# A graph attention layer and a mixture of experts on one core: the expert stage adds its results in the output tensor, with an index bound on the scatter

## The chip, the cores and the metric

The kernel runs on one core of a Trainium2 chip. The metric is the device time of one execution in microseconds (us), as the median of several runs. The engines are TensorE (PE for matmuls, PEld for weight loads), VectorE (DVE), ScalarE (ACT), GpSimd (POOL) and SyncE (SP); each has its own instruction stream, and they wait for each other through semaphores. A name with a q behind it (POOLq) stands for the sequencer of that engine. DMA transfers are issued from SyncE, ScalarE or GpSimd and run on 16 DMA engines; indirect ones (gather and scatter by a list of row numbers) are issued from GpSimd here.

## The reference

The input is x, 6250 rows (nodes) of 256 numbers, and a list of 106,250 edges. First comes a graph attention layer, then a mixture of experts, each on the normalised x and each added back to it:

```python
x = x + gnn(layernorm(x), edges, ...)            # this sum is called x2 in the kernel
x = x + ffn(layernorm(x)[None], ...)[0]

# ffn, for xf = layernorm(x2):
gate_logits = xf @ Wg + bg
top_w, top_i = jax.lax.top_k(gate_logits, 2)     # two of eight experts for each row
top_w = softmax(top_w)
w_dense = sum(one_hot(top_i, 8) * top_w[..., None], axis=1)
for e in range(8):
    h = gelu(xf @ W1[e] + b1[e])                 # 256 -> 1024
    out = out + w_dense[:, e:e+1] * (h @ W2[e] + b2[e])   # 1024 -> 256
```

All of it is in float32. The final result is x2 plus, for each of the 6250 rows, the two weighted results of its experts: 12,500 additions of a row of 256 numbers (1 KB).

## The kernel before

The program is a row of stages. Each stage is a block (nc.Block) in which the five engines run their own streams, and at its end all engines meet in a barrier: every engine executes a DRAIN, GpSimd collects them and then lets all of them go on. These instructions carry the line at which the stage's function opens: 135 for the node stage, 402 for the edge stage, 838 for the settle stage, 1384 for the expert stage, 1588 for the output stage.

**Node stage and edge stage.** They compute the products of the attention layer and walk over the edges in 832 tiles of 128; GpSimd gathers a tile's source rows with one indirect DMA (L561). The change does not touch them.

**Settle stage.** It works on 49 tiles of 128 nodes in nine groups. It normalises the attention result, adds x and has x2 in the buffer xr. SyncE stores x2 in the DRAM tensor `total` (called "summed" in the profile) at L1021, one DMA for each group, and waits for these stores at the end of its stream. Then the second normalisation is done, the two experts of each row are chosen, and GpSimd scatters each row to the two slots it gets in `slot_rows` (L990, 98 indirect DMAs). Beside its 256 numbers a row of `slot_rows` carries its two weights, its first expert and its node number. An expert's rows lie one after the other; behind the last one a full tile of padding rows is copied, so that the last tile of each expert is filled up. The node numbers of the padding rows are N, N+1, ... (up to N+127 in a tile), with N = 6250. Tiles that no expert needs read rows that are only padding.

**Expert stage** (L1382 to L1583). It runs over EXP_TILES = 105 tiles of 128 slots. That is the greatest number that 12,500 rows in eight experts can need. Buffers are double, b = i % 2. For tile i:

- SyncE loads the 128 rows in four DMAs (L1467) and the columns with weights and node numbers in one more (L1471).
- VectorE transposes the rows in blocks of 32 (L1515), copies the expert's W1 from the resident weights into w1s (L1531), and takes weights and node numbers out of `side` (L1502 to L1510).
- TensorE does 16 matmuls for the hidden layer (L1571) and then eight for the result of the tile before (L1558); the profile counts two records for each.
- ScalarE applies gelu (L1485).
- VectorE adds the second bias (yb, L1521) and multiplies by the gate (ys, L1524).
- GpSimd scatters the 128 result rows by node number into `total`, adding them there (L1455). Before it does, it waits until the scatter of the tile before has landed (L1454), because two tiles may add to the same node. Its stream is written out for all 105 tiles, the others' are loops.

VectorE waits for scatter i - 2 before it writes yb and ys of tile i (L1520), and TensorE waits for yb of the tile before last before it writes that half of psY. The padding rows' results are added too, in rows of `total` from N on, which has NRES = N + 256 rows for that.

**Output stage** (L1586 to L1605). Rows 0 to N-1 of `total` are copied to the output tensor `out` by two DMAs from DRAM to DRAM, one half issued from SyncE and one from ScalarE. SyncE waits for both.

Of the kernel before, what the change touches and what calls it, by code (L numbers as in the profile page):

```python
# [8 lines left out]
ALU = mybir.AluOpType  # L9
# [3 lines left out]
P = 128  # L13
N = 6250
D = 256
# [22 lines left out]
XR = D + 4  # L38
EXP_TILES = (2 * N + E * (P - 1)) // P
assert EXP_TILES % 2 == 1 and EXP_TILES <= SLOT_TILES  # L40
NRES = N + 2 * P
CAP = 6400
assert CAP >= N + P
FILL = 2
# [65 lines left out]
def make_identity(nc, pool, ident, sem):  # L110

    nc.gpsimd.memset(ident[:, :], 0.0).then_inc(sem, 1)
    pool.wait_ge(sem, 1)
    nc.gpsimd.affine_select(out=ident[:, :], in_=ident[:, :], compare_op=ALU.not_equal, fill=1.0,
                            base=0, pattern=[[-1, P]], channel_multiplier=1).then_inc(sem, 1)
# [1266 lines left out]
def expert_stage(nc, slot_rows, total, tile_expert, tile_expert_f, tile_row, w1, b1, w2, b2, weights):  # L1382

    with ExitStack() as ctx:
# [3 lines left out]
        def sem(name):  # L1388
            return ctx.enter_context(nc.semaphore(name))
# [35 lines left out]
        y_added = [sem(f"y_added{b}") for b in range(2)]  # L1425
        block = ctx.enter_context(nc.Block())
# [18 lines left out]
        @block.gpsimd  # L1445
        def _(pool):
            make_identity(nc, pool, ident, ident_made)

            for i in range(EXP_TILES):
                b = i % 2  # L1450
                pool.wait_ge(y_done, i + 1)

                if i > 0:
                    pool.wait_ge(y_added[1 - b], 16 * ((i + 1) // 2))  # L1454
                nc.gpsimd.indirect_dma_start(total, bass.IndirectOffsetOnAxis(node[:, b, :], 0), ys[:, b, :], None,  # L1455
                                             compute_op=ALU.add).then_inc(y_added[b], 16)
            pool.wait_ge(y_added[0], 16 * (EXP_TILES // 2 + 1))
            pool.wait_ge(y_added[1], 16 * (EXP_TILES // 2))

# [123 lines left out]
            down(EXP_TILES - 1, 0, EXP_TILES // 2)  # L1583


def output_stage(nc, total, out):  # L1586

    with ExitStack() as ctx:
        written = ctx.enter_context(nc.semaphore("written"))
        block = ctx.enter_context(nc.Block())  # L1590
        ROWS = N * D // P // 2

        def half(n):
            flat = total[0:N, :].rearrange("n d -> (n d)").rearrange("(s p c) -> s p c", s=2, p=P)
            to = out.rearrange("n d -> (n d)").rearrange("(s p c) -> s p c", s=2, p=P)
            return to[n], flat[n]

        @block.sync
        def _(sp):
            sp.dma_start(*half(0)).then_inc(written, 16)  # L1600
            sp.wait_ge(written, 32)

        @block.scalar
        def _(act):
            act.dma_start(*half(1)).then_inc(written, 16)  # L1605


def build(nc, x, srcT, dstT, dst_prev, firsts, lasts, W, a_src, a_dst, gamma, beta, Wg, bg, W1, b1, W2, b2, out):
    def dram(name, shape):
        return nc.dram_tensor(name, shape, F32, kind="Internal").ap()  # L1610

    table = dram("table", (N, ROW))
    sdst = nc.dram_tensor("sdst", (NPAD, PARTS * H), BF16, kind="Internal").ap()
    total = dram("summed", (NRES, D))
    slot_rows = dram("slot_rows", (E * CAP + FILL * P, XR))
    blank_rows = dram("blank_rows", (FILL * P, XR))

    with ExitStack() as kept:
        def sb(name, shape, dt=F32):
            return kept.enter_context(nc.sbuf_tensor(name, shape, dt))  # L1620

        mvx = sb("mvx", [P, NTILE, 2])
        stdx = sb("stdx", [P, NTILE])
        tile_expert = sb("tile_expert", [P, SLOT_TILES], I32)
        tile_expert_f = sb("tile_expert_f", [P, SLOT_TILES])
        tile_row = sb("tile_row", [P, SLOT_TILES], I32)
        weights = kept.enter_context(nc.semaphore("weights"))
        node_stage(nc, x, W, a_src, a_dst, table, sdst, mvx, stdx)

        region = sb("region", [P, 3 * NPAD + W1_SIZE])  # L1630
        acc = region[:, 0:3 * NPAD].rearrange("p (n k) -> p k n", k=3)
        spare = region[:, 3 * NPAD:]
        w1 = spare.rearrange("p (k n) -> p k n", k=KD)
        w2 = region[:, 0:W2_SIZE].rearrange("p (m n) -> p m n", m=KF)
        edge_stage(nc, table, sdst, srcT, dstT, dst_prev, firsts, lasts, acc, spare, slot_rows, blank_rows)
        settle_stage(nc, acc, mvx, stdx, x, gamma, beta, Wg, bg, W1, W2, w1, w2, weights, slot_rows, blank_rows, total,
                     tile_expert, tile_expert_f, tile_row)
        expert_stage(nc, slot_rows, total, tile_expert, tile_expert_f, tile_row, w1, b1, w2, b2, weights)
        output_stage(nc, total, out)


# [32 lines left out]
```

## Time and profile before

| | us |
|---|---|
| median of 3 runs | 2270.13 |
| lowest and highest | 2267.78, 2270.26 |
| the profiled execution itself | 2268.62 |
| its span, from the first instruction to the last | 2265.9 |
| TensorE busy in the span | 1903.9 (84%) |
| VectorE busy | 1397.3 (62%) |
| GpSimd busy | 1098.2 (48%) |
| ScalarE busy | 1078.6 (48%) |
| DMA traffic | 216.66 MB |

The page of the profile cuts the span into 40 equal slices of 56.6 us; a digit is the busy share of a slice in tenths. The node stage lies in the first two slices, the edge stage reaches to 1209 us, the settle stage to 1482 us, the expert stage to 2243.7 us, and the output stage is the rest. Busy times count the engines' own work; DRAIN, semaphore and DMA-issuing instructions are the sequencers' and stand in the view of a source line with a q behind the engine. The time to landing of a DMA is counted from the start of its issue.

### The profile page before, as it was taken

Reading aid. Unit: us, or ns where it says so; the run is one execution under the profiler, and the core shown is the slowest. Engines: PE = TensorE matmul, PEld = TensorE weight load, DVE = VectorE, ACT = ScalarE, POOL = GpSimd, SP = SyncE. Lnnn points to the kernel's source line nnn. Section 1 sums busy time; section 2 is a strip of 40 time slices with the busy share of each in tenths; the row PEclk is TensorE's granted clock in tenths of the full one; section 3 lists DMA queues with packets and bytes.
Section 4 is the critical chain, followed back from the end, with each engine's and each line's share of the span. In section 5 each row is a group of like instructions: output and inputs, shape, how many; then the busy total and the mean of one; then the engine's idle time right before and its main releaser. Section 6 shows DMA issues by size and latency. Waiting matters only on the chain. (4 is left out here: it accounts for less than half of the span.)

```text
span 2265.9 us, 52640 instructions
## 1 busy us (share of the span) xinstructions
PE 1903.9 (84%) x13107; PEld 1513.0 (67%) x13108; DVE 1397.3 (62%) x4829; ACT 1078.6 (48%) x2373; POOL 1098.2 (48%) x1130
## 2 busy tenths in 40 slices
PE   6468998998999999889985455269999999999993
PEld 5346666666666666666653344269999999999993
DVE  5257777777777777777776998524444444444441
ACT  3346666665665666666654555223333333333331
POOL 1377777777777777777750245612222222222221
PEclk9779999999999999999996555589999999999997
DMA  5444444444444444444436754322222222222224
GB/s 171 124 117 115 113 114 111 115 115 111 116 110 112 114 109 116 114 111 112 112 89 141 197 181 145 114 46 38 38 38 38 37 37 38 37 37 37 37 37 127
DMA packets 316110, 216.66 MB, mean 96 GB/s; under 512 B 229373, under 2 KB 283241, under 8 KB 315677
## 3 DMA queue, kind: packets, MB, share of 16 engines
q0 software_dynamic: 60144, 139.29, 25.3%
q1 hardware_dynamic: 249089, 65.61, 14.6%
q10 hardware_dynamic: 6828, 11.21, 1.5%
q8 instruction: 16, 0.26, 0.1%
q14 instruction: 33, 0.27, 0.0%
HBM read 175.35 MB, written 48.07 MB: 99 GB/s over the span
## 5 line engine op out<-in xcount | busy, mean ns | idle before, releaser
L561 POOL DMA_INDIRECT region<-table,idx x832 | 809.1, 973 | 273.6 <-issue 222.9
L625 ACT COPY region<-psA 128x384 f32 x832 | 566.9, 681 | 371.9 <-DVE tmp L759 304.6
L823 PE MATMUL psA<-region 128*128 128x129 f32 x3328 | 608.5, 308 | 2.0 <-DVE region L749 1.8
L823 PEld LDWEIGHTS psA<-region 128*128 128x128 f32 x3328 | 461.7, 201 | 68.7 <-issue 30.9
L1485 ACT ACTIVATE hT<-psH_x,b1T 128x128 f32<-128x128 f32 x840 | 239.3, 368 | 489.9 <-PE psH_x L1571 489.9
L1455 POOL DMA_INDIRECT summed<-ys,node x105 | 163.5, 1557 | 588.9 <-DVE ys L1524 588.9
L1571 PEld LDWEIGHTS psH_x<-xT_x,w1s 128*128 128x128 f32 x3360 | 393.4, 193 | 12.0 <-issue 6.7
L1571 PE MATMUL psH_x<-xT_x,w1s 128*128 128x128 f32 x3360 | 394.0, 276 | 6.5 <-DVE w1s L1531 6.5
L1558 PE MATMUL psY<-region,hT 128*128 x1680 | 380.1, 379 | 0.7 <-DVE yb L1521 0.7
L1558 PEld LDWEIGHTS psY<-region,hT 128*128 128x128 f32 x1680 | 311.2, 190 | 39.0 <-issue 1.1
L823 PE MATMUL psA<-region,Eb 128*8 128x129 f32 x1664 | 333.8, 284 | 0.0
L749 DVE TENSOR_TENSOR region<-region,psE 128x1024 f32<-128x1024 f32 x208 | 251.0, 1207 | 1.8
L766 DVE TENSOR_TENSOR psA<-psA,tmp 128x6 f32<-128x6 f32 x832 | 138.8, 167 | 103.8 <-PE psA L823 75.1
L1515 DVE STREAM_TRANSPOSE xT_x<-xs 128x256 f32<-128x256 f32 x105 | 46.7, 445 | 223.2 <-DMA side<-slot_rows 129.3
L990 POOL DMA_INDIRECT slot_rows<-xall,pos x98 | 105.1, 1072 | 149.9 <-DVE pos L1261 122.7
L1531 DVE COPY w1s<-region 128x2048 f32 x105 | 128.8, 1226 | 45.7 <-issue 45.7
L823 PEld LDWEIGHTS psA<-region,Eb 128*8 128x8 f32 x1664 | 80.8, 87 | 107.4 <-issue 13.9
L759 DVE TENSOR_TENSOR tmp<-psA,XK 128x6 f32<-128x6 f32 x832 | 136.5, 164 | 22.4 <-DVE psA L766 0.3
L678 DVE TENSOR_TENSOR region<-iota_f,rel 128x512 f32<-128x512 f32 x208 | 143.3, 690 | 5.5 <-issue 3.7
L1521 DVE TENSOR_TENSOR yb<-psY,b2b 128x256 f32<-128x256 f32 x105 | 44.5, 424 | 157.1 <-PE psY L1558 157.1
L601 ACT COPY ST<-psS 128x512 bf16<-128x512 bf16 x208 | 122.2, 587 | 40.2 <-PE psS L782 36.2
L782 PE MATMUL psS<-ident_b,region 128*128 128x128 bf16 x832 | 84.3, 225 | 31.7 <-DVE region L678 30.1
(212 smaller groups left out, 1583.9 us busy)
## 6 DMA issues: line engine op xcount, KB each, us to landing
region<-in_ffn_W SPq DMA_DIRECT2D x16, 1024.0 KB, 17.1
xs<-slot_rows SPq DMA_DIRECT2D x420, 32.0 KB, 1.8
sdw<-sdst SPq DMA_DIRECT2D x832, 6.0 KB
region<-table,idx POOLq DMA_INDIRECT x832
xr<-in_x SPq DMA_DIRECT2D x8, 768.0 KB, 6.6
summed<-xr SPq DMA_DIRECT2D x8, 768.0 KB, 4.7
table<-row SPq DMA_DIRECT2D x5, 924.0 KB
xt<-in_x ACTq DMA_DIRECT2D x5, 896.0 KB, 10.0
```

The costliest lines, as they stand in the source:

```text
L561: nc.gpsimd.indirect_dma_start(G[:, b, t, :], None, table, bass.IndirectOffsetOnAxis(idx[:, b, t:t + 1], 0)).then_inc(gathered[b], 16)
L625: nc.scalar.copy(acc[:, :, bass.ds(values[0][t % QT], P)], columns(t)[:, :, 0:P]).then_inc(acc_copied, 1)
L678: nc.vector.tensor_tensor(S[:, b, c * QT:(c + 1) * QT, 0:P], iota_f[:, 0:1, :].broadcast_to([P, QT, P]), rel[:, q][:, :, None].broadcast_t ...
L749: nc.vector.tensor_tensor(rows, rows, psE[:, c * QT * H:(c + 1) * QT * H].rearrange("p (t h) -> p t h", t=QT) [:, :, :, None].broadcast_to ...
L759: nc.vector.tensor_tensor(tmp[:, :, :], columns(t + SLOTS - 1)[:, :, P:P + 1].broadcast_to([P, 3, 2]), XK[:, b, t, :, :], ALU.mult).then_i ...
L766: nc.vector.tensor_tensor(ends, ends, tmp[:, :, :], ALU.add).then_inc(carried, 1)
L823: last = nc.tensor.matmul(out, lhs, S[:, b, t, :], start=True, stop=True)
L1455: nc.gpsimd.indirect_dma_start(total, bass.IndirectOffsetOnAxis(node[:, b, :], 0), ys[:, b, :], None, compute_op=ALU.add).then_inc(y_added ...
L1485: done = nc.scalar.activation(hT[:, b, m, :], psH[:, b, n, (m - n * MH) * P:(m - n * MH + 1) * P], ACT.Gelu, bias=b1T[:, bass.ds(e * KF + ...
L1531: nc.vector.tensor_copy(w1s[:, b, :, :], w1[:, :, bass.ds(e * FF, FF)]).then_inc(w1_placed, 1)
L1558: done = nc.tensor.matmul(psY[:, b, 0:D], hT[:, b, m, :], w2[:, m, bass.ds(e * D, D)], start=(m == 0), stop=(m == KF - 1))
L1571: done = nc.tensor.matmul(psH[:, b, n, (m - n * MH) * P:(m - n * MH + 1) * P], w1s[:, b, k, m * P:(m + 1) * P], turned[:, k, :, :], start= ...
```

## The change

`total` is no longer a tensor of its own: the settle stage stores x2 in `out`, and the expert stage scatters and adds there. The scatter gets `bounds_check=N - 1, oob_is_err=False`: a row whose number is greater than N - 1 is skipped without an error, since `out` has only N rows and the padding rows' numbers begin at N. The output stage and the function that builds it are gone, and with them NRES. Waits and semaphores of the other stages are the same.

```diff
--- before.py
+++ after.py
@@ -38,7 +38,6 @@
 XR = D + 4
 EXP_TILES = (2 * N + E * (P - 1)) // P
 assert EXP_TILES % 2 == 1 and EXP_TILES <= SLOT_TILES
-NRES = N + 2 * P
 CAP = 6400
 assert CAP >= N + P
 FILL = 2
@@ -1453,7 +1452,7 @@
                 if i > 0:
                     pool.wait_ge(y_added[1 - b], 16 * ((i + 1) // 2))
                 nc.gpsimd.indirect_dma_start(total, bass.IndirectOffsetOnAxis(node[:, b, :], 0), ys[:, b, :], None,
-                                             compute_op=ALU.add).then_inc(y_added[b], 16)
+                                             bounds_check=N - 1, oob_is_err=False, compute_op=ALU.add).then_inc(y_added[b], 16)
             pool.wait_ge(y_added[0], 16 * (EXP_TILES // 2 + 1))
             pool.wait_ge(y_added[1], 16 * (EXP_TILES // 2))
 
@@ -1583,35 +1582,12 @@
             down(EXP_TILES - 1, 0, EXP_TILES // 2)
 
 
-def output_stage(nc, total, out):
-
-    with ExitStack() as ctx:
-        written = ctx.enter_context(nc.semaphore("written"))
-        block = ctx.enter_context(nc.Block())
-        ROWS = N * D // P // 2
-
-        def half(n):
-            flat = total[0:N, :].rearrange("n d -> (n d)").rearrange("(s p c) -> s p c", s=2, p=P)
-            to = out.rearrange("n d -> (n d)").rearrange("(s p c) -> s p c", s=2, p=P)
-            return to[n], flat[n]
-
-        @block.sync
-        def _(sp):
-            sp.dma_start(*half(0)).then_inc(written, 16)
-            sp.wait_ge(written, 32)
-
-        @block.scalar
-        def _(act):
-            act.dma_start(*half(1)).then_inc(written, 16)
-
-
 def build(nc, x, srcT, dstT, dst_prev, firsts, lasts, W, a_src, a_dst, gamma, beta, Wg, bg, W1, b1, W2, b2, out):
     def dram(name, shape):
         return nc.dram_tensor(name, shape, F32, kind="Internal").ap()
 
     table = dram("table", (N, ROW))
     sdst = nc.dram_tensor("sdst", (NPAD, PARTS * H), BF16, kind="Internal").ap()
-    total = dram("summed", (NRES, D))
     slot_rows = dram("slot_rows", (E * CAP + FILL * P, XR))
     blank_rows = dram("blank_rows", (FILL * P, XR))
 
@@ -1633,10 +1609,9 @@
         w1 = spare.rearrange("p (k n) -> p k n", k=KD)
         w2 = region[:, 0:W2_SIZE].rearrange("p (m n) -> p m n", m=KF)
         edge_stage(nc, table, sdst, srcT, dstT, dst_prev, firsts, lasts, acc, spare, slot_rows, blank_rows)
-        settle_stage(nc, acc, mvx, stdx, x, gamma, beta, Wg, bg, W1, W2, w1, w2, weights, slot_rows, blank_rows, total,
+        settle_stage(nc, acc, mvx, stdx, x, gamma, beta, Wg, bg, W1, W2, w1, w2, weights, slot_rows, blank_rows, out,
                      tile_expert, tile_expert_f, tile_row)
-        expert_stage(nc, slot_rows, total, tile_expert, tile_expert_f, tile_row, w1, b1, w2, b2, weights)
-        output_stage(nc, total, out)
+        expert_stage(nc, slot_rows, out, tile_expert, tile_expert_f, tile_row, w1, b1, w2, b2, weights)
 
 
 # ---- launch: one core; inputs and outputs as the reference has them ----
```

## Rows read from the trace of the kernel before

**Rows 1.** The page: the slices' rows of TensorE and of the DMA engines.
```profile
PE   6468998998999999889985455269999999999993
...
GB/s 171 124 117 115 113 114 111 115 115 111 116 110 112 114 109 116 114 111 112 112 89 141 197 181 145 114 46 38 38 38 38 37 37 38 37 37 37 37 37 127
```

**Rows 2.** Table of stretches: us, busy PE, PEld, DVE, ACT, POOL (instructions); clock; DMA share, GB/s.
```profile
1505.00:2233.40 728.40, 726.41 (x4951) 682.76 (x4949) 318.89 (x932) 234.88 (x824) 161.89 (x104) 1.00 0.28 37
2226.00:2237.20 11.20, 5.41 (x24) 4.10 (x22) 2.20 (x9) 0.00 (x0) 3.13 (x2) 0.94 0.21 24
2237.20:2243.70 6.50, 0.00 (x0) 0.00 (x0) 0.00 (x0) 0.00 (x0) 0.00 (x0) 0.50 0.00 0
2243.70:2266.00 22.30, 0.00 (x0) 0.00 (x0) 0.00 (x0) 0.00 (x0) 0.00 (x0) 0.50 0.86 287
```

**Rows 3.** The chain of waits from 2229 us: start, us, what.
```profile
2232.72 0.02 POOLq L1454
...
2233.43 1.57 POOL summed L1455
```

**Rows 4.** DMA issues from 2226 us: line, queue, count, KB, us to landing.
```profile
out<-summed SPq DMA_DIRECT2D x1, 3125.0 KB, 19.9
out<-summed ACTq DMA_DIRECT2D x1, 3125.0 KB, 21.7
```

**Rows 5.** Instructions of L1384, expert stage's exit: min/median/max ns, first and last start us.
```profile
L1384 POOLq DRAIN  x1: 6207/6207/6207, 2237.3 to 2237.3; - x1
...
L1384 PEldq EVENT_SEMAPHORE  x1: 51/51/51, 2243.7 to 2243.7; - x1
```

**Rows 6.** Instructions of L1588, the exit of the output stage.
```profile
L1588 POOLq DRAIN  x1: 46/46/46, 2243.7 to 2243.7; - x1
...
L1588 SPq COMPARE_BRANCH  x1: 38/38/38, 2265.5 to 2265.5; - x1
...
L1588 PEldq EVENT_SEMAPHORE  x1: 51/51/51, 2265.8 to 2265.8; - x1
```

**Rows 7.** Timeline of the tail: start us, us, instruction, idle time before it.
```profile
2232.80 0.35 DVE L1524 TENSOR_SCALAR ys<-yb,gate 128x256 f32<-128x256 f32 x1
2233.43 1.57 POOL L1455 DMA_INDIRECT summed<-ys,node  x1 [2.87 <-DVE ys L1524]
...
2243.78 0.58 ACTq L1605 DMA_DIRECT2D out<-summed  x1
```

**Rows 8.** Instructions of L838, the exit of the settle stage.
```profile
L838 SPq DRAIN  x1: 7/7/7, 1464.9 to 1464.9; - x1
...
L838 POOLq DRAIN  x1: 8065/8065/8065, 1473.7 to 1473.7; - x1
```

**Rows 9.** Instructions of L402, the exit of the edge stage.
```profile
L402 POOLq DRAIN  x1: 11057/11057/11057, 1170.3 to 1170.3; - x1
```

**Rows 10.** Instructions of L561, the gathers of the edge stage.
```profile
L561 POOL DMA_INDIRECT region<-table,idx x832: 940/946/3490, 99.7 to 1175.6; - x167
```

**Rows 11.** Stores of x2, L1021: us to landing.
```profile
DMA to landing us min/median/max: 3.9/4.7/13.8
```

**Rows 12.** Instructions of L1455, the scatter with addition.
```profile
L1455 POOL DMA_INDIRECT summed<-ys,node x105: 1555/1555/1646, 1505.3 to 2233.4; - x105
...
DMA to landing us min/median/max: 3.5/3.8/5.3
```

**Rows 13.** Instructions of L990, the plain scatters of the settle stage.
```profile
L990 POOL DMA_INDIRECT slot_rows<-xall,pos x98: 967/972/1582, 1280.4 to 1466.1; - x98
...
DMA to landing us min/median/max: 2.4/2.6/7.4
```

**Rows 14.** Timeline of one tile of the expert stage.
```profile
2208.01 1.55 POOL L1455 DMA_INDIRECT summed<-ys,node  x1 [5.57 <-DVE ys L1524]
...
2211.35 1.23 DVE L1531 COPY w1s<-region 128x2048 f32 x1 [0.42 <-issue]
...
2214.95 1.56 POOL L1455 DMA_INDIRECT summed<-ys,node  x1 [5.38 <-DVE ys L1524]
```

## The prediction

> **What bounds the kernel now.** I read the page first: from slice 27 on TensorE is at 9 tenths in every slice, until the last slice drops to 3 tenths while the GB/s row jumps from 37 to 127 [rows 1]. The table of stretches takes that apart. From 1505 to 2233.4 us TensorE is busy 726 of 728 us. From 2237.2 to 2243.7 no engine and no DMA is busy, and from 2243.7 to the end only DMAs are, at 287 GB/s [rows 2]. So the tiles of the expert stage are bound by TensorE, and behind them lies a serial end of 28.7 us, which is where this change acts. The chain of waits is a trap here: its last piece is the scatter at 2233.43 us [rows 3], since it goes back from the last engine instruction and not from the last landing; neither the idle 6.5 us nor the copy is in it. The list of DMA issues has the copy: two halves of 3,125 KB, 19.9 and 21.7 us to landing [rows 4]. The sequencers' rows of the two stages fill in the rest. At the exit of the expert stage (L1384) a DRAIN of GpSimd starts at 2237.3 and lasts 6207 ns; the barrier's last event is at 2243.7 for 51 ns [rows 5]. At the exit of the output stage (L1588) SyncE is released at 2265.5 by the copy, and the barrier's last event is at 2265.8, again for 51 ns [rows 6].
>
> **The output stage goes.** It has nothing beside it: the copy starts at 2243.78, right behind the barrier [rows 7], and the end follows its landing. What vanishes is the stretch from one barrier's last event to the other's: 2265.8 - 2243.7 = 22.1 us. The copy's 21.7 plus 0.4 for the wait and the barrier gives the same. What does not vanish is the DRAIN of 6.2 us: it belongs to the exit of the expert stage, which stays and becomes the end of the program. Taking everything behind the last scatter's landing (28.7 us) would be the easy overestimate.
>
> Does the DRAIN keep its length? The settle stage's is 8065 ns [rows 8]; the edge stage's is 11057 ns from 1170.3 [rows 9], of which 6.3 us lie beside the last gathers (the last starts at 1175.6 and takes 0.95 [rows 10]), so 4.8 alone; the output stage's own, with nothing issued by GpSimd since the last, is 46 ns [rows 6]. What it waits for no row shows. I take 6.2, the row of the same exit, with 4.8 and 8.1 as ends: -1.4 to +1.9 us.
>
> **x2 goes to the output.** The nine stores of L1021 only change their destination. They land after 4.7 us in the median [rows 11], and SyncE, which waits for them at the end of the settle stage, is done at 1464.9 while GpSimd's DRAIN holds that barrier until 1481.8 [rows 8]. Cover is 17 us: at nothing, also if `out` took twice as long to write.
>
> **The scatter-add gets a bound and another destination.** Each of the 105 takes GpSimd 1555 ns and lands 3.8 us from its start [rows 12]. No indirect DMA of the trace has a bound. The nearest rows are the plain scatters, 972 ns and 2.6 us to landing [rows 13], so that the addition is a feature worth 0.58 us of GpSimd. Call the price of bound and destination together x, per scatter. From below, a check could spare work on skipped rows until the instruction is as short as a plain one, x = -0.6. From above, the work could be done twice, x = +1.6. I take 0, nearest to the row of the same instruction. A register that is loaded with the bound has GpSimd's idle 5.4 to 5.6 us before each scatter as cover [rows 14]: nothing.
>
> Within the stage any x up to 2.9 us is hidden. From 1505.3 [rows 12] to the second last scatter at 2229.0 there are 103 tiles, 7.03 us each. A scatter waits until the one before it has landed (L1454) and then for ys. Its own cycle is 3.8 us to landing and 0.3 from the release to the start (ys ends at 2233.15, the scatter starts at 2233.43 [rows 7]), together 4.1 us; cover is TensorE's work on a tile. Queued behind GpSimd's wait are only the next scatters, and behind those VectorE's yb two tiles later.
>
> Uncovered is the tail. The last scatter was free to go at 2232.72 [rows 3] and waited for ys until 2233.15, 0.4 us of room, so a positive x costs x at the last scatter and x - 0.4 at the one before it: 2.8 us for x = 1.6, nothing for x = 0.
>
> The last scatters are special. 105 tiles hold 13,440 rows for 12,500 used ones. Routing the inputs as the reference does fills 101 tiles, so the last four scatters carry only padding, and with the bound they move no row. Before, the last one had landed by 2237.2, where the idle stretch begins [rows 2], 3.8 us after its start. Plain scatters land at the earliest 2.4 us from the start, 1.4 after their 0.97 us of GpSimd [rows 13]; with 1.55 us of GpSimd that would be 3.0, a gain of 0.8. The ends are no gain, and a landing together with the instruction's end, 2.2 us. I take 0.4.
>
> **Sum.** The profiled execution took 2268.6 us around a span of 2265.9; the 2.7 us outside it stay. 22.1 + 0.4 = 22.5 less: span 2243.4, execution 2246.1. The median of the three runs is 2270.1, 1.5 above the profiled one, and the time is compared with it: 2270.1 - 22.5 = **2247.6 us**. The forecast's own range: the DRAIN -1.4 to +1.9, x up to +2.8, the empty scatters -1.8 to +0.4, and the three runs are spread over 2.5 us; not all at once, 2243.5 to 2252.
>
> **Rivals.**
> 1. *Part of it comes back at the exit.* The bounded scatter is dear in the tail (+2.8) and the DRAIN goes to 8.1 (+1.9). For it: the DRAIN differs by 2 to 3 us from exit to exit, its cause unseen. Against: it is the same exit behind the same number of DMAs. Time 2247.6 + 4.7 = 2252.3.
> 2. *The scatter becomes the bound of the expert stage: slower.* GpSimd looks at 128 indices by itself, or the addition lands later in `out`, and the cycle of 4.1 + x passes 7.03. From x = 2.9 on each of 102 tiles grows by x - 2.9. With 5.7 us lost in the tail the 22.1 are used up at x = 2.9 + (22.1 - 5.7)/102 = 3.06, a DMA_INDIRECT of 4.6 us instead of 1.56. At x = 3.5 the time is 2270 - 22 + 6.6 + 61 = 2316. For it: among the gathers of L561 one took 3490 ns beside a median of 946 [rows 10], so such an instruction can be stretched. Against: the 105 scatters are alike (1555/1555/1646), and x would be five times the price of the addition. The point may lie lower. A scatter's work ends at 2209.56, and VectorE's copy of w1s begins at 2211.35 for 1.23 us [rows 14]; if that copy held up the scatter's work, an x over 1.8 would bring 1.2 more, and the cycle 4.1 + 1.8 + 1.2 = 7.1 is over the tile. Then slower begins near x = 2. I give 0.03 to the higher point and 0.01 to the lower.
> 3. *The program does not get shorter:* a wait or transfer comes with the other kind of tensor, or the moved buffers slow gathers and loads by as much. Time 2266 to 2270. For it no row speaks. Against: the exit behind the copy took 0.4 us, with no further transfer.
>
> On that lower point the Trainium skill has a rule. SBUF — State Buffer, section Who interferes with whom: VectorE in a two-port mode and GpSimd shut each other out of SBUF for a whole instruction, and GpSimd cannot write the descriptors of its DMAs meanwhile. By it nothing of the sum changes while x is under 1.8, and it speaks for the lower point beyond. The trace does not decide it: scatter and copy never meet in it.
>
> **How the numbers follow.** Forecast 0.84, rival 1 0.09, rival 2 0.04, rival 3 0.03. A measurement of this kernel can tell about 0.2%, 4.5 us, from no change. Forecast and rival 1 are faster by more than that, 0.93; the same 0.03 (rival 3); slower 0.04 (rival 2). The range goes from the lower end of the forecast's own, 2243.5, over rival 1 to 2253; rivals 2 and 3 and some error in the bounds are left out.
>
> **What would show it.** Right: no issue out<-summed; the last engine row is a scatter near 2233.4; the DRAIN of L1384, about 6.2 us, is the last thing before the barrier, whose last event is at 2243 to 2244; tiles are 7.03 us apart as before. A step is wrong if DMA_INDIRECT at the scatter's line is far from 1.56 us, if its landing is far from 3.8 (3.0 to 3.8 for the last), or if the DRAIN is outside 4.8 to 8.1. Idle time of VectorE before yb that ends with the scatter's landing would be rival 2. The whole is wrong if the span is outside 2239 to 2249.

## The result, and the profile after

Timed on the same chip, in four runs each, the changed kernel takes 2247.68 us (2247.1 to 2248.09) and the kernel before 2268.95 us (2267.75 to 2270.26): ratio 0.9906 (0.9889 to 0.9923), 21.3 us less. Forecast were 2247.6 us and 22.5 less. That the two times agree to 0.1 us is luck: the kernel before came out 1.2 us below the 2270.1 that the forecast started from, and the saving is 1.2 us smaller than forecast. The profiled execution took 2247.9 us around a span of 2245.9; forecast were 2246.1 and 2243.4.

The page of the changed kernel, TensorE's slices and the DMA engines': the last slice is at 7 tenths and moves 17 GB/s, where it had 3 tenths and 127 GB/s [rows 1]. The 7 and not 9 is the tail, some 11 us behind the last matmul.

```profile
PE   6469898998998998999996454339999999999997
...
GB/s 172 125 116 115 111 114 113 111 114 110 116 115 109 112 112 115 113 110 115 109 111 94 218 160 158 122 72 38 37 38 37 36 36 37 38 37 38 38 38 17
```

The stretches of the expert stage (columns as in [rows 2]). The fourth stretch of [rows 2], 22.3 us at 287 GB/s, has no successor; the idle one stays, 6.6 us for 6.5.

```profile
1505.00:2236.00 731.00, 729.06 (x4968) 685.52 (x4966) 312.27 (x934) 234.91 (x824) 161.85 (x104) 1.00 0.26 36
2236.00:2239.30 3.30, 0.00 (x0) 0.00 (x0) 0.00 (x0) 0.00 (x0) 1.57 (x1) 0.81 0.02 0
2239.30:2245.90 6.60, 0.00 (x0) 0.00 (x0) 0.00 (x0) 0.00 (x0) 0.00 (x0) 0.50 0.00 0
```

Line numbers are one lower than before: the scatter is L1454. It answers to [rows 12]. The median is the same to the nanosecond, and there is a row that before did not have: GpSimd's sequencer moves the bound into a register, once for each scatter.

```profile
L1454 POOLq MOVE  x105: 29/29/29, 1507.7 to 2235.8; - x105
L1454 POOL DMA_INDIRECT out<-ys,node x105: 1555/1555/1647, 1508.5 to 2236.6; - x105
...
DMA to landing us min/median/max: 2.7/3.9/4.2
```

The same view for the destination `out` from 2200 us on, which holds the last six scatters. The minimum and the median are both 2.7: the last four scatters, which have only padding, land a microsecond earlier than the others.

```profile
L1454 POOL DMA_INDIRECT out<-ys,node x6: 1555/1555/1573, 2204.0 to 2236.6; - x6
...
DMA to landing us min/median/max: 2.7/2.7/4.1
```

The timeline of the tail, to be laid beside [rows 7]. Before, the scatter started 0.28 us after the end of ys; now ys ends at 2235.80 and the scatter starts at 2236.58, 0.78 us later.

```profile
2235.45 0.35 DVE L1523 TENSOR_SCALAR ys<-yb,gate 128x256 f32<-128x256 f32 x1
2236.58 1.57 POOL L1454 DMA_INDIRECT out<-ys,node  x1 [2.87 <-DVE ys L1523]
```

The chain of waits has what lies between (start, us, what). The move at 2235.84 stands where the wait for ys ends, and half a microsecond of issue follows it. In [rows 3] the row of the same line is at 2232.72, where the landing of the scatter before released GpSimd, and that was ahead of the end of ys.

```profile
2235.84 0.03 POOLq L1454
2235.86 0.51 issue
2236.37 0.02 POOLq L1457
2236.39 0.19 issue
2236.58 1.57 POOL out L1454
```

The exit of the expert stage, L1383, answers to [rows 5]: GpSimd is released at 2239.3 by the last landing, its DRAIN takes 6207 ns again, and behind the barrier's last event there is nothing.

```profile
L1383 POOLq COMPARE_BRANCH  x1: 41/41/41, 2239.3 to 2239.3; - x1
L1383 POOLq DRAIN  x1: 6207/6207/6207, 2239.5 to 2239.5; - x1
...
L1383 PEldq EVENT_SEMAPHORE  x1: 51/51/51, 2245.9 to 2245.9; - x1
```

**Where the span's 20.0 us come from.** The output stage is 22.1 less. From the end of the last ys to the barrier it was 10.6 us (2233.15 to 2243.7) and is 10.1 (2235.80 to 2245.9): 0.5 less. That is 22.6, close to the forecast. But the last ys ends 2.65 us later than before. The exits of the two stages ahead show most of it:

```profile
L401 PEldq EVENT_SEMAPHORE  x1: 51/51/51, 1212.3 to 1212.3; - x1
```

```profile
L837 PEldq EVENT_SEMAPHORE  x1: 51/51/51, 1484.2 to 1484.2; - x1
```

Before, these events were at 1209.5 and 1482.0. So 2.8 us arose before the change touches anything, and 0.6 of it was gone after the settle stage. Two more profiles of the same changed kernel, below, have the edge stage 2.1 and 2.9 us shorter than this one, so most of it is a difference from execution to execution. Over all profiles of this document the edge stage is 1118.9 to 1119.6 us long in the three kernels that keep `total`, and 1116.9 to 1122.7 us in the eleven that do not; a microsecond from the tensors' new places is neither shown nor excluded by that.

### The profile page after: what moved, and what is told of

Its sections match the earlier page's. It is cut to its first block and busy times, and to the rows that moved or that the text cites. A ratio compares the mean times of both kernels' runs of the same rounds, so it can differ in the third digit from the quotient of the medians.

```text
span 2245.9 us, 52731 instructions
## 1 busy us (share of the span) xinstructions
PE 1903.4 (85%) x13107; PEld 1513.2 (67%) x13108; DVE 1391.3 (62%) x4829; ACT 1078.7 (48%) x2373; POOL 1101.4 (49%) x1130
## 5 line engine op out<-in xcount | busy, mean ns | idle before, releaser
L1454 POOL DMA_INDIRECT out<-ys,node x105 | 163.4, 1556 | 589.8 <-DVE ys L1523 583.5
## 6 DMA issues: line engine op xcount, KB each, us to landing
xt<-in_x ACTq DMA_DIRECT2D x5, 896.0 KB, 10.1
```

## Experiments

All were timed against the kernel before on the same chip; intervals are of the ratio to it.

**The changed kernel again**, measured two more times, as the yardstick for the others.

> The changed kernel once more, as a second profile and for a narrower interval. The first profile has 22.1 us less for the output stage, 1.0 less for the last landing (2.7 instead of 3.7 us), 0.5 more between ys and the scatter, and 3.6 us more in the edge stage, which the change does not touch. Theory 1 (the edge stage's length is chance of its 832 gathers): in this profile the edge stage differs again, anywhere from 1118 to 1123 us, and the median is 2246 to 2248. Theory 2 (the buffers' new places slow the gathers for good): 1122 to 1123 again. Under both the expert stage's DRAIN is 6.2 us and its last four scatters land after 2.7 us.

> The changed kernel a third time, on the same chip and with the same runs of before, to set the kernel with the additional DRAINs beside it: 2245 to 2248, ratio 0.989 to 0.991, with the expert stage 761.5 us and its DRAIN 6207 ns again.

Measured: 2245.66 us against 2268.14, ratio 0.9899 (0.9883 to 0.9915), and 2245.42 against 2266.32, ratio 0.9912 (0.9896 to 0.9927). With the first, three comparisons give 21.3, 22.5 and 20.9 us less. Spans of the profiles are 2241.3 and 2243.8, where the first had 2245.9. The DRAIN is 6207 ns in both; the third's expert stage took 762.9 us, where 761.5 was expected. Seventeen runs of the kernel before, on the first of these chips, lie between 2261.7 and 2273.8: one execution says little about 2 us.

**The output stage alone taken away**; `total` stays, the scatter has no bound, and `out` is not written at all.

```diff
-        output_stage(nc, total, out)
```

> One part alone: the kernel before without its output stage. x2 and the sums stay in the tensor of their own, with padding rows and no bound; out is not written, that is the part left out. Theory 1: the whole gain of the change is this stage, so 22.1 us less than before, plus up to 0.7 us that the changed kernel also saves outside the span: 2246 to 2247. The last scatter starts 0.3 us after ys and lands after 3.7 us, the DRAIN stays 6.2 us and ends the program. Rival: the DRAIN of the expert stage's exit is short or long depending on whether a stage follows; then it is not 6.2 and the time is off by the same amount. Theory 2 of the first run would show here as an edge stage as short as before (1119 us).

Measured: 2248.55 us, ratio 0.9914 (0.9898 to 0.9929), 19.6 less than before, DRAIN 6207 ns as before. The interval is 16.1 to 23.1 us less, so it holds the 22.1; the median is 1.5 us above the 2246 to 2247 that was expected. The removed stage carries the result by itself. What is left for the other edits is 2.9 us by the medians; by the tails of the traces it is 0.5 (1.0 - 0.5, next two experiments). The intervals of the two ratios overlap, and no trace shows where the rest would come from: it stays open.

**The bound alone**, with `total` and the output stage kept.

```diff
-                                             compute_op=ALU.add).then_inc(y_added[b], 16)
+                                             bounds_check=N - 1, oob_is_err=False, compute_op=ALU.add).then_inc(y_added[b], 16)
```

> The other part alone: the kernel before, with the index bound on the scatter, and the copy kept. Expected from the changed kernel's trace: the register move takes over the wait for ys, and the scatter starts 0.75 us after ys instead of 0.27, so 0.5 us more at the last scatter; empty scatters land after 2.7 instead of 3.7 us, 1.0 less; together 0.5 us less, 2268 to 2269, not to be told from before. Rival: the bound costs GpSimd work for each scatter in the long run; then yb waits for landings and the time grows by 100 times the excess over 2.9 us.

Measured: 2268.40 us, ratio 1.0001 (0.9992 to 1.0011). Its scatters take 1555 ns. In the timeline of its tail ys ends at 2235.16 and the scatter starts 0.76 us later; that scatter lands after 2.7 us. Both effects of the tail belong to the bound, not to the destination.

```profile
2234.81 0.35 DVE L1524 TENSOR_SCALAR ys<-yb,gate 128x256 f32<-128x256 f32 x1
2235.92 1.57 POOL L1455 DMA_INDIRECT summed<-ys,node  x1 [2.87 <-DVE ys L1524]
```

**The bound in a register that is loaded once.**

```diff
+            regs = nc.alloc_registers("bound", [mybir.EngineType.Pool])
+            nc.regs_mov(regs, N - 1)
+            bound = nc.snap(regs, min_val=N - 1, max_val=N)
             for i in range(EXP_TILES):
...
-                                             bounds_check=N - 1, oob_is_err=False, ...
+                                             bounds_check=bound, oob_is_err=False, ...
```

> The changed kernel with the bound kept in a register that is loaded once ahead of the 105 scatters, so that no register move stands between the wait for ys and the scatter. If the 0.5 us behind ys come from the move that carries the wait (theory), the scatter starts 0.27 us after ys again, the expert stage is 0.5 us shorter than the changed kernel's 761.6 and the rest is the same; the time is 0.5 us less, under what a measurement can tell. Rival: the bounded instruction itself is decoded more slowly; then 0.75 us stay.

Measured: 2246.18 us, ratio 0.9901 (0.9886 to 0.9916); against the changed kernel on this chip (2245.66) a difference cannot be told. The trace can tell it. The row of the moves is gone, and in the timeline the scatter starts 0.28 us after ys (2235.83), as in the kernel before:

```profile
2235.48 0.35 DVE L1525 TENSOR_SCALAR ys<-yb,gate 128x256 f32<-128x256 f32 x1
2236.11 1.57 POOL L1456 DMA_INDIRECT out<-ys,node  x1 [2.87 <-DVE ys L1525]
```

So the 0.5 us was the move: the chain shows the wait for ys ending at it, and the scatter still to be issued behind it; the scatter of this kernel is bounded too and starts as early as one without a bound, so it isn't the bounded instruction that is slow to start.

**How dear may a scatter be?** This is rival 2's point. The changed kernel, with three memsets of 128x512 on GpSimd, one after the other, between the waits and the scatter (some 2 us), and the same with six (some 4 us).

```diff
+                for k in range(3):        # 6 in the second kernel
+                    nc.gpsimd.memset(dump[:, :], 0.0).then_inc(held, 1)
+                    pool.wait_ge(held, 3 * i + k + 1)
                 nc.gpsimd.indirect_dma_start(total, ...
```

> The changed kernel with three memsets of 128x512 on GpSimd between the waits and each scatter, each waiting for the one before: x of about 2.0 us more per scatter. By the prediction's cycle (landing 3.9, hand-over up to 0.75, x 2.0: 6.7 of the tile's 7.03 us) the tiles stay 7.03 us apart and only the tail grows, by 2.0 to 3.0 us: 2248 to 2249 beside 2245.7. The scatter's 1.55 us of work now reach into VectorE's copy of w1s. Rival (the lower point): the two hold each other up; then DMA_INDIRECT or the copy is longer than 1.56 or 1.23 us by up to 1.2, and with the cycle over 7.03 the time rises by 20 us or more.

> The same with six memsets, x of about 4.0 us. By the prediction's cycle a scatter now needs 3.9 + 4.0 + 0.3 to 0.75 = 8.2 to 8.7 us, over the tile's 7.03, so the tiles follow the scatter and about 102 of them grow by 1.2 to 1.7: 120 to 170 us more than the changed kernel, 2366 to 2416, with VectorE's yb waiting for a landing. Rival: the cycle has more slack than was worked out, for instance since the waits overlap over two buffers; then it grows by less than 60 us.

Measured with three: 2259.56 us, ratio 0.9958 (0.9941 to 0.9974), 14 us above the changed kernel's 2245.5 of its two other measurements, where a scatter with nothing in its way would have cost some 2 to 3. The instructions of the scatter's line, and the waits from 1515 to 2230 us (waiting engine, for what: us in total, times, longest):

```profile
L1459 POOL DMA_INDIRECT out<-ys,node x105: 1568/2343/2498, 1508.0 to 2247.3; - x105
...
DMA to landing us min/median/max: 2.7/4.5/4.8
```

```profile
POOL dump L1457 <- DMA out<-ys,node: 232.1, 100, 2.6
...
DVE node L1506 <- DMA out<-ys,node: 94.3, 99, 1.3
```

The timeline of one of its tiles:

```profile
1906.58 2.36 POOL L1459 DMA_INDIRECT out<-ys,node  x1 [0.78 <-POOL dump L1457]
...
1907.63 1.23 DVE L1535 COPY w1s<-region 128x2048 f32 x1 [0.42 <-issue]
...
1911.31 1.69 POOL L1457 MEMSET dump<- 128x512 f32 x3 [2.37 <-DMA out<-ys,node]
...
1913.78 2.36 POOL L1459 DMA_INDIRECT out<-ys,node  x1 [0.78 <-POOL dump L1457]
```

The delayed scatter runs from 1906.58 and would have ended at 1908.14; VectorE's copy of w1s comes in at 1907.63 and goes to 1908.86, and the scatter ends at 1908.94, 0.8 us late. Then 4.73 us from its start to the next memset, 1.69 of memsets and 0.78 to the next scatter are 7.20, more than a tile's 7.03: the scatter's cycle has become the bound, and VectorE waits for its landing in nearly every tile. Over the stage the starts of the scatters are 7.13 us apart (from 1508.0 to 2242.0 for 103 tiles) instead of 7.03; that is 10 of the 14 us, and some 2.6 more lie in the tail. The copy itself kept its 1.23 us, in 101 of the 105 tiles. In each of the 102 tiles where the two meet, the scatter ends 0.08 to 0.12 us behind the copy's end, whenever it began.

The Trainium skill's rule, SBUF — State Buffer, section Who interferes with whom, has VectorE in a two-port mode and GpSimd's writing of descriptors shut each other out, the one that comes first holding the other up for its whole instruction. This trace agrees in part: the scatter is held up beside the copy, but it had come first, the copy didn't wait for it, and of the 1.23 us of copy 0.8 are lost. Here the measurement decides.

Measured with six: 2401.35 us, ratio 1.0574 (1.0555 to 1.0594), some 156 us above the changed kernel and inside the 120 to 170 that the cycle gave. Starts of the scatters are 8.46 us apart ((2393.1 - 1512.9) / 104). Here the scatter begins some 0.5 us before the end of the copy and takes 1.96 us in the median, 0.4 more than alone. About 1 us into the scatter VectorE's ys begins, and it is longer too; it takes 0.35 us in all other kernels:

```profile
L1459 POOL DMA_INDIRECT out<-ys,node x105: 1568/1957/2109, 1512.9 to 2393.1; - x105
```

```profile
L1528 DVE TENSOR_SCALAR ys<-yb,gate x105: 352/593/602, 1508.2 to 2384.4; 128x256 f32<-128x256 f32 x105
```

**Does the DRAIN wait for the landing?** The register version, with GpSimd's last waits for y_added moved to the end of SyncE's stream, so that the DRAIN can begin before the last scatter has landed.

```diff
-            pool.wait_ge(y_added[0], 16 * (EXP_TILES // 2 + 1))
-            pool.wait_ge(y_added[1], 16 * (EXP_TILES // 2))
...
             load(EXP_TILES // 2, 0)
+            sp.wait_ge(y_added[0], 16 * (EXP_TILES // 2 + 1))
+            sp.wait_ge(y_added[1], 16 * (EXP_TILES // 2))
```

> The changed kernel with the bound in a register loaded once, and with the two last waits for the scatters' landing moved from GpSimd to the end of SyncE's stream, so that GpSimd's DRAIN starts with the last scatter instead of behind its landing. Theory: the DRAIN takes a fixed time of GpSimd's own, as at the exit of the edge stage, where it ended 4.8 us behind the last gather's end in both profiles while landings were still under way; then the barrier comes 4.8 us behind the scatter's end instead of 7.5, the span is 2.7 us shorter than that of the kernel with the register alone. If it is 6.2 us from the scatter's end, 1.3 us shorter. Rival: the DRAIN waits for the landing itself and then takes its 6.2 us; no change.

Measured: 2245.83 us, ratio 0.989 (0.9872 to 0.9908). The exit of the stage, and the last scatter from the timeline:

```profile
L1383 POOLq DRAIN  x1: 8029/8029/8029, 2235.5 to 2235.5; - x1
L1383 SPq COMPARE_BRANCH  x1: 38/38/38, 2238.4 to 2238.4; - x1
...
L1383 PEldq EVENT_SEMAPHORE  x1: 51/51/51, 2243.7 to 2243.7; - x1
```

```profile
2235.69 1.57 POOL L1456 DMA_INDIRECT out<-ys,node  x1 [2.87 <-DVE ys L1525]
```

The scatter ends at 2237.26, its landing releases SyncE at 2238.4, and the DRAIN goes on to 2243.5. That is 6.2 us behind the scatter's end, the same length as when it started behind the landing. So it does not wait for the landing, and nothing of the 6.2 us is done ahead of it, in the 1.3 to 2.3 us in which GpSimd waits for the landing in the other kernels. The stage, from exit to exit, is 1.2 us shorter than that of the register version.

**101 tiles instead of 105.** This kernel is valid for these inputs only, whose routing fills 101.

```diff
-EXP_TILES = (2 * N + E * (P - 1)) // P
+EXP_TILES = 101
```

> The changed kernel with 101 tiles in the expert stage instead of 105. For these inputs the last four hold only padding, so nothing is left out, but it would not do for every input. Theory: tiles of padding cost as much as full ones, bound or not, since TensorE sets the pace: 4 times 7.03 = 28.1 us less, 2217.5 beside 2245.7. The bound spares their 1 KB writes only, which were hidden. The last scatter is then one that moves rows and lands after 3.8 us, 1.1 more: 2218.7. DRAIN: if its 6.207 us depend on the number of scatters since the last DRAIN it changes, otherwise it stays to the nanosecond.

Measured: 2216.79 us, ratio 0.9768 (0.9747 to 0.9788); 28.9 less than the changed kernel (2245.66) for four tiles of 7.03, 28.1 in all. The expert stage itself is 26.3 us shorter than in the first profile of the changed kernel, and the rest is spread ahead of it. The last scatter now has real rows and lands after 3.8 us, and the DRAIN is shorter:

```profile
L1383 POOLq DRAIN  x1: 5881/5881/5881, 2209.3 to 2209.3; - x1
```

That it differs with the number of scatters, and is 6207 in every kernel with 105, was the lead to the next two.

**DRAINs where they are covered.** The kernel of the DRAIN experiment, with one more DRAIN of GpSimd after the scatter of tile 99 (then five scatters follow), and one with two more, after tiles 65 and 102.

```diff
+                if i == EXP_TILES - 6:    # second kernel: i in (EXP_TILES - 40, EXP_TILES - 3)
+                    pool.drain()
```

> The kernel with the bound in a register and SyncE's last waits, plus one more DRAIN on GpSimd, written behind the scatter of tile 99, five scatters before the end. So far the DRAIN ended 6.2 us behind the last scatter's end after 105 scatters and began behind the landing for 5.9 after 101, so its length goes with what GpSimd issued. Theory 1: a DRAIN works off something that piles up since the last one; then the one behind tile 99 takes about 6 us, of which at most 1 delays the next scatter and nothing the tiles, and the last one is short, 1 us or less: the program ends when the last landing is in, 1.2 us behind the scatter's end, about 5 us earlier, 2241 beside 2245.8. Theory 2: the length is that of GpSimd's state after a DMA, whatever came before: 4.8 to 8.1 us again at the end, and no gain.

> The same with two further DRAINs, behind the scatters of tiles 65 and 102. Theory 1: 66, 37 and 2 scatters since the DRAIN before make three lengths in that order, the last near zero. Theory 2: three lengths between 4.8 and 8.1 us that do not follow the numbers, as the 8.1 after 98 and 6.2 after 105 do not.

Measured with one: 2241.66 us, ratio 0.9868 (0.9852 to 0.9885), 30.9 less than before. Its two DRAINs, in the views of their lines:

```profile
L1459 POOLq DRAIN  x1: 8166/8166/8166, 2201.2 to 2201.2; - x1
```

```profile
L1383 POOLq DRAIN  x1: 3179/3179/3179, 2233.8 to 2233.8; - x1
L1383 SPq COMPARE_BRANCH  x1: 37/37/37, 2236.7 to 2236.7; - x1
L1383 SPq DRAIN  x1: 7/7/7, 2236.9 to 2236.9; - x1
...
L1383 PEldq EVENT_SEMAPHORE  x1: 51/51/51, 2237.1 to 2237.1; - x1
```

The timeline, GpSimd alone:

```profile
2201.46 1.56 POOL L1456 DMA_INDIRECT out<-ys,node  x1 [5.38 <-DVE ys L1527]
2210.18 1.56 POOL L1456 DMA_INDIRECT out<-ys,node  x1 [7.16 <-issue]
...
2234.00 1.57 POOL L1456 DMA_INDIRECT out<-ys,node  x1 [2.87 <-DVE ys L1527]
```

A DRAIN's row begins when the sequencer comes to it, so its length is to be taken from the end of the scatter ahead: 2201.2 + 8.17 is 6.4 us behind 2203.02, and 2233.8 + 3.18 is 1.4 us behind 2235.57. The early one makes the next scatter 1.7 us late (2210.18 for 2201.46 + 7.03), more than the 1 us that was expected, and nothing waits for that one yet. The last DRAIN, 1.4 us where 1 or less was expected, has stopped being alone in deciding: it ends at 2236.95, SyncE is released by the landing at 2236.7 and through with its own DRAIN at 2236.9, and the barrier follows. From exit to exit the stage is 755.9 us long, 3.8 less than that of the DRAIN experiment above.

Measured with two, one run: 2240.89 us. Its DRAINs:

```profile
L1459 POOLq DRAIN  x2: 4864/5830/6795, 1963.6 to 2223.6; - x2
```

```profile
L1383 POOLq DRAIN  x1: 3062/3062/3062, 2235.0 to 2235.0; - x1
```

Counted from the end of the scatter ahead of each:

| scatters since the last DRAIN | us |
|---|---|
| 2 | 1.3 |
| 5 | 1.4 |
| 37 | 3.1 |
| 66 | 5.0 |
| 100 | 6.4 |
| 101 | 5.9 |
| 105 | 6.2 |

The lengths of the last two lines are from kernels whose DRAIN begins behind the landing. In the expert stage the length of the DRAIN goes with the scatters since the last one, as if it worked off something that they leave behind; with few of them 1.3 to 1.4 us remain, and between 2 and 66 it grows by about 0.06 us for each. Above 100 it is flat, or not in order. Two rivals are out: the kernels with three and six memsets per tile issue 315 and 630 more instructions on GpSimd, the second takes 157 us longer, and their DRAINs are 6207 ns like the others. So it is neither GpSimd's other work nor the time that has gone by. What it is that scatters leave behind no trace shows, and the count does not carry over to other DMAs: behind the 832 gathers of the edge stage it takes 4.8 to 5.0 us in all the profiles.

**The same in the settle stage too.** The kernel with one DRAIN after tile 99, and in the settle stage one ahead of group 6, and the last waits for the scatters moved from GpSimd to SyncE.

```diff
+                if g == 6:
+                    pool.drain()
...
-            pool.wait_ge(scattered[(G - 1) % 2], scattered_by(G - 1))
-            pool.wait_ge(scattered[G % 2], scattered_by(G - 2))
...
             sp.wait_ge(padded, 16 * E)
+            sp.wait_ge(scattered[(G - 1) % 2], scattered_by(G - 1))
+            sp.wait_ge(scattered[G % 2], scattered_by(G - 2))
```

> The kernel with the additional DRAIN at tile 99, and the same done at the exit of the settle stage: a DRAIN on GpSimd ahead of the seventh of nine groups, where GpSimd has waited 6.2 us for positions, and the last waits for scatters moved to SyncE. If a DRAIN works off what piled up (about 1.2 us and 0.05 for each scatter), the exit DRAIN has 26 scatters behind it and takes 2 to 3 us from the last scatter's end at 1467.6, so that the stage ends with the last landing, near 1473.7 instead of 1482: 7 to 8 us less than the kernel with the one additional DRAIN, 2233 to 2235 where before is 2268 to 2270. Rival: the 8065 ns of that exit, the same in every profile, belong to the scatter of 106 rows before it and not to a number; then they stay, from the scatter's end, and only 5 to 6 us of the wait for landing are saved.

Measured: 2232.74 us, ratio 0.9854 (0.9838 to 0.987), 12.7 less than the changed kernel's 2245.42, measured beside it. It is faster than both kernels of this document. The exit of its settle stage answers to [rows 8], and the last scatter of that stage is from the timeline:

```profile
L837 POOLq DRAIN  x1: 10577/10577/10577, 1462.8 to 1462.8; - x1
L837 SPq COMPARE_BRANCH  x1: 38/38/38, 1472.4 to 1472.4; - x1
...
L837 PEldq EVENT_SEMAPHORE  x1: 51/51/51, 1473.5 to 1473.5; - x1
```

```profile
1464.94 1.56 POOL L991 DMA_INDIRECT slot_rows<-xall,pos  x1 [0.30 <-issue]
```

The barrier is at 1473.5 instead of 1482.0; the stage is 265.1 us long instead of 272.6, as was expected. Where the time came from is another matter. The DRAIN still takes 6.9 us behind the last scatter's end at 1466.5, though only the 26 scatters of the last three groups stand between it and the extra one; the expectation for so few was 2 to 3 us. The extra DRAIN itself stands behind 72 scatters, and it ends at 1430.2, 6.2 us behind the end of the last of them at 1423.97:

```profile
L982 POOLq DRAIN  x1: 17573/17573/17573, 1412.6 to 1412.6; - x1
```

```profile
1423.00 0.97 POOL L991 DMA_INDIRECT slot_rows<-xall,pos  x1 [0.31 <-issue]
```

So in this stage 26 scatters leave more than 72. Most of the gain is that the last DRAIN no longer starts behind the landing, which comes at 1472.4: the two run beside each other. In the kernel before, it started 6.1 us behind the last scatter's end. The extra DRAIN brought 8.1 to 6.9 at most; a version without it was not run.

## Why the prediction was right, point by point

- **The output stage, 22.1 less: right.** Alone it gave 19.6 by the medians, with 22.1 inside the interval, and in the traces its exit follows the expert stage's by 22.1 with it (the same in the kernel with the bound alone) and is absent without.
- **The DRAIN stays, 6.2: right,** and 6207 ns in every kernel with 105 scatters whose last wait is on GpSimd. What sets its length stood open in the prediction; for this stage it is now narrowed to the scatters since the last DRAIN. The bounds of 4.8 and 8.1 came from stages with other scatters and gathers, and were too wide for this exit.
- **x2's stores at nothing: right** as far as the settle stage shows, 271.9 us from exit to exit for 272.5. They were not timed by themselves.
- **The scatter's price x = 0: right.** 1555 ns with bound, and 7.03 us from tile to tile.
- **"A register that is loaded with the bound … nothing": this step failed at the last scatter.** The cover of 5.4 to 5.6 us is there only if the move may run ahead of the wait. It carries the wait, and costs 0.5 us, which is covered in 104 tiles and not in the last. The conclusion "nothing" was wrong for that one.
- **The empty scatters: the term was too small.** Taken were 0.4 less, measured 1.0 (3.7 to 2.7 us to landing), and by the prediction's own sign, 3.0 to 3.8 for the last landing, this step was wrong. My estimate by the plain scatters, a landing of 3.0, gave 0.8; I had halved it between two bounds. The two errors, +0.5 and -0.6, cancel, so that the sum of 22.5 meets the 22.6 in the traces is luck as far as these two parts go.
- **"The 2.7 us outside it stay": too large.** Outside its span the profiled execution took 2.0 us, and the fifteen runs of the changed kernel took 1.8 to 2.1. The 2.7 were those of one execution: the runs of the kernel before have 1.7 to 3.0, 2.2 in the mean.
- **The three runs' spread of 2.5 us was taken too small.** Runs of the kernel before lie up to 12 us apart, and the edge stage alone was between 1116.9 and 1122.7 us long over the 14 profiles. The span's forecast was missed by 2.5 us, which is what arose ahead of the last ys; with it the signs "a scatter near 2233.4" and "2243 to 2244" for the barrier were missed, at 2236.58 and 2245.9.
- **Rival 2: the mechanism is there, but with its lower point.** With three memsets a scatter starts 2.5 us behind the end of ys instead of 0.28, so x is some 2.25; the cycle reaches 7.1 to 7.2 us and 14 us are lost, two thirds of the gain. The point of 3.06 assumed that scatter and copy never meet, and is wrong; the prediction had given it three times the chance of the lower one. Break-even is not at 2 but somewhat above 2.25, where the kernel was still 0.4% faster than before; with 103 us more for each further microsecond of x, an estimate from the tiles, some 2.3. It did not come to that only because x was 0.
- **Rivals 1 and 3:** the DRAIN did not grow, and nothing came in the place of the copy.

Three things stay open. Of the 2.9 us between the changed kernel and the one without its output stage the tails explain 0.5. The settle stage's DRAIN of 8.1 us behind 98 plain scatters, and 6.9 behind those of three groups, does not follow the count found in the expert stage (and 6.2 behind 72 does not follow from the other two); its last two scatters, of 106 rows, take 1.58 us and up to 7.4 to landing, but whether they are the cause was not tried. And a version that leaves out tiles of padding for any routing, some 28 us here, was not built.

## What to carry to other kernels

Before a serial end is costed, split it at its barriers: what belongs to a stage that stays (here a DRAIN of 6.2 us) is no gain of removing the next one, but can be won by itself, by a DRAIN placed earlier under cover and by letting another engine wait for the landings. Work that has 2.9 us of slack by a sum of cycle times has it only as long as it does not slide under another engine's instruction, so look in the timeline at what starts next on VectorE. And an operand that costs no time on the engine can still move the wait to an earlier instruction, which matters where nothing follows to cover it.

## What was not expected of the hardware

- GpSimd's DRAIN is no formality behind indirect DMAs. It took from 1.3 us (2 scatters since the last DRAIN) to 6.4 us (100) from the end of the last scatter, and not for the landing. Where GpSimd had issued no DMA since the last one it took 46 ns [rows 6] and, at the exit of the node stage, 0.28 us.
- A scatter with all its rows skipped takes GpSimd the full 1555 ns and lands 2.7 us from its start, where one that moves its rows takes 3.7 to 3.9.
- A bound given as a number costs a MOVE of 29 ns, and 0.5 us of latency at a scatter that has nothing to cover its wait.
- A scatter beside a whole copy of VectorE (1.23 us) grew from 1.56 to 2.36 us and ended 0.08 us behind the copy, and the copy did not grow. A scatter that began 0.5 us before the copy's end grew to 1.96 us, and VectorE's multiplication, which began 1 us into that scatter, grew from 0.35 to 0.59 us.
